# Gathered rows scaled on ScalarE and summed by reductions on VectorE, experts on a ring of three PSUM banks, and new emission weights

## The chip, the cores and the metric

The kernel runs on one core of a Trainium2 chip. Its time is the time of one execution on the device, in microseconds (us). Five instruction queues matter: TensorE (PE, with its weight loads shown apart as PEld), VectorE (DVE), ScalarE (ACT), GpSimd (POOL) and SyncE (SP). Each works strictly in the order in which the program wrote its instructions down, and waits at the first one whose semaphore has not been reached.

## The reference

Eight samples pass through a tower of four layers. A sample is 1025 tokens of 64 numbers (one class token and 64 x 16 patches), in fp32. In the kernel's order:

- front: patch embedding (`tokens`), a phasor memory (`phasor`), a causal attention of four heads of width 16 (`rotary`), a mixture of eight SwiGLU experts (`experts`: for each expert `silu(x w1) * (x w3)` times `w2`, weighted by a top-2 router, added up), a selective state space (`state_space`) and the queries of the next stage (`key_queries`);
- middle: a product-key lookup. For every token and each of eight heads 64 + 64 scores give the best 16 of 4096 table rows per head, with softmax weights `w`; the result is `sum_k w[k] * table[index[k]]` over the 16 rows, each of 128 numbers (a key and a value of 64);
- back: a causal attention of eight heads of width 64 over those keys and values (`heads`), slice attention (`slices`), a second mixture (`moe`), a recurrence and a gated mixture (`gated`), then the store.

## The kernel before, in words

The 1025 tokens stand as nine tiles of 128 (the last holds one token). Three **lanes** work on three samples at a time: the front lane on sample b, the middle lane on b-1, the back lane on b-2. `one_pass` writes one such pass down and ends it with a barrier of all engines. There are ten passes: front alone, front and middle, six with all three lanes (a loop), middle and back, back alone.

**What sets the order.** Each lane is a generator: at every step it writes some instructions on several engines and yields a cost. `merge` always lets the lane with the smallest sum of costs write next, and `paced(weight, stage)` multiplies a stage's costs by a weight (`front_lane`, `back_lane`); `gather_lane` yields 3.0 for each of its first 28 steps and 5.7 after. The costs decide nothing but the order of the instructions in each queue; a lane whose costs add up to less than the others' has all its instructions written before the pass is over.

**The middle lane** (`gather_lane`). `search(job)`, 28 steps per tile, finds the 16 indices and weights of a tile on DVE, while the tile before is gathered. A tile's 8 heads x 16 rows are 32 groups of four rows. POOL starts each row by one indirect DMA (L1646; one index per token, 128 rows of 128 numbers), into `rows`, a ring of 32 row tiles, that is eight groups. One step after POOL's, DVE waits for a group to land and multiplies and adds its four rows into two accumulators (`tensor_scalar` L1768 for the first two of a head, `scalar_tensor_tensor` L1770 for the others); after the fourth group of a head it adds the two into `kv_tile` (L1778). POOL may overwrite a group when DVE has used it, eight groups later. After 32 groups SP stores `kv_tile` to DRAM (L1580).

**The experts** (`experts`). For each half of an expert (85 of 170 hidden units): PE multiplies by w1 (three matmuls over 1152 tokens, L411 by way of `columns`), ACT takes the silu (L1271), PE multiplies by w3 into the same PSUM banks, DVE multiplies the two (L1283); after both halves PE multiplies by w2 (L1261) and DVE weighs and adds the result (L1292, L1295). All of it uses one PSUM region, so each of these steps waits for the one before.

**Attention** (`attention`), in front and back: per tile of queries PE scores (L726), DVE masks and takes maxima (L828, L832), ACT takes exponentials (L787), PE transposes them (L739), ACT copies the transposes out (L798), PE multiplies by the values (L753).

Of the kernel before, what the change touches and what calls it, by code (L numbers as in the profile page):

```python
# [9 lines left out]
ALU = mybir.AluOpType  # L10
# [3 lines left out]
P = 128  # L14
# [222 lines left out]
def build(nc, io, out, n_batch=N_BATCH):  # L237
    ctx = ExitStack()
    with ctx:
# [125 lines left out]
        rows = sb("rows", [P, 2 * TOPK, P])  # L365
        acc = sb("acc", [P, 2, P])
# [849 lines left out]
        def experts():  # L1216
# [4 lines left out]
            w1, w3 = arena.take("w1", [C, 2, 2 * HID0]), arena.take("w3", [C, 2, 2 * HID0])  # L1221
            w2 = arena.take("w2", [HB, 2, 4, C])
            gate, hid = arena.take("gate", [HB, NP]), arena.take("hid", [HB, 2, NP])
            part = arena.take("part", [P, NT, C])
            weights_in0, weights_in1, gate_in, up_in, gated, hid_out, expert_out, weighed, added = front.signals(
                "weights_in0", "weights_in1", "gate_in", "up_in", "gated", "hid_out", "expert_out", "e_weighed", "e_added")
            weights_in = (weights_in0, weights_in1)

            def sync(sp):
                for pair in range(4):  # L1230
                    s = pair % 2
                    if pair >= 2:
                        sp.wait_ge(*expert_out(2 * pair - 2))
                    for dst, src in ((w1, "f_w1"), (w3, "f_w3")):
                        sp.dma_start(dst[:, s], io[src][:, 2 * pair * HID0:2 * (pair + 1) * HID0]
                                     ).then_inc(*weights_in[s].up(16))
                    sp.dma_start(w2[:, s], io["f_w2"][:, 4 * pair:4 * pair + 4]).then_inc(*weights_in[s].up(16))
                    for _ in range(10 if pair >= 1 else 0):
                        yield 0.0

            def tensor(pe):
                for i in range(16):
                    pair, s = i // 4, (i // 4) % 2
                    if i % 4 == 0:
                        pe.wait_ge(*weights_in[s](48 * (pair // 2 + 1)))
                    w = slice((i % 4) * HB, (i % 4 + 1) * HB)
                    if i >= 1 and i % 2 == 0:
                        pe.wait_ge(*weighed(i // 2))
                    elif i >= 1:
                        pe.wait_ge(*hid_out(i))  # L1250
                    columns(R, HB, [(w1[:, s, w], xT[0:C])]).then_inc(*gate_in.up())
                    yield 1.5
                    pe.wait_ge(*gated(i + 1))
                    columns(R, HB, [(w3[:, s, w], xT[0:C])]).then_inc(*up_in.up())
                    yield 1.5
                    if i % 2 == 1:
                        pe.wait_ge(*hid_out(i + 1))
                        for t in range(NT):
                            o = psum[:, R + t * C:R + (t + 1) * C]
                            for j in range(2):  # L1260
                                last = nc.tensor.matmul(o, hid[:, j, t * P:(t + 1) * P], w2[:, s, i % 4 - 1 + j, :],  # L1261
                                                        start=(j == 0), stop=(j == 1))
                        last.then_inc(*expert_out.up())
                        yield 2.0

            def scalar(act):
                for i in range(16):
                    act.wait_ge(*gate_in(i + 1))
                    if i >= 1:
                        act.wait_ge(*hid_out(i))  # L1270
                    nc.scalar.activation(gate[:], psum[0:HB, R:R + NP], ACT.Silu).then_inc(*gated.up())  # L1271
                    yield 1.5
                    yield 0.0
                    if i % 2 == 1:
                        yield 0.0

            def vector(dve):
                for i in range(16):
                    dve.wait_ge(*gated(i + 1))
                    dve.wait_ge(*up_in(i + 1))  # L1280
                    if i >= 2:
                        dve.wait_ge(*expert_out(i // 2))
                    nc.vector.tensor_tensor(hid[:, i % 2, :], gate[:], psum[0:HB, R:R + NP],  # L1283
                                            ALU.mult).then_inc(*hid_out.up())
                    yield 1.5
                    if i % 2 == 1:
                        e = i // 2
                        dve.wait_ge(*expert_out(e + 1))
                        if e:
                            dve.wait_ge(*added(e))  # L1290
                        o = psum[:, R:R + NT * C].rearrange("p (t c) -> p t c", c=C)
                        nc.vector.tensor_tensor(part[:], o, rt_w[:, :, e:e + 1].broadcast_to([P, NT, C]),  # L1292
                                                ALU.mult).then_inc(*weighed.up())
                        dve.wait_ge(*weighed(e + 1))
                        nc.vector.tensor_tensor(flat(x_tok), flat(x_tok), flat(part), ALU.add).then_inc(*added.up())  # L1295
                        yield 1.5
                    yield 0.0

            yield from front.stage(sp=sync, pe=tensor, act=scalar, dve=(vector, 1))
# [249 lines left out]
        def gather_lane(b):  # L1549

            (tile_in, half_in, sims, shifted, exps, search_step, found, acc_even, acc_odd, summed, kv_stored, stood, last_ix,
             last_rows, last_in, last_out) = mid.signals(
                "tile_in", "half_in", "sims", "s_shifted", "exps", "search_step", "found", "acc_even", "acc_odd", "summed",
# [5 lines left out]
            def row(n, k):  # L1559

                return rows[:, n % 8 * 4 + k, :]
# [6 lines left out]
            def sync(sp):  # L1568
                for step in range(steps):
# [6 lines left out]
                    n = step - JOB - 1  # L1576
                    if n >= 32 and n % 32 == 0:
                        t = n // 32 - 1
                        sp.wait_ge(*summed(PKH * (t + 1)))
# [9 lines left out]
            def tensor(pe):  # L1589
                for step in range(steps):  # L1590
# [16 lines left out]
                    if step == JOB + GROUPS + 2:  # L1607
# [12 lines left out]
            def scalar(act):  # L1620
                for step in range(steps):
# [39 lines left out]
            def vector(dve):  # L1661
                step = Steps(dve, search_step)

                def search(job):
# [69 lines left out]
                    if t >= 2:  # L1734
                        for own in (acc_even, acc_odd):
                            dve.wait_ge(*own(64 * (t - 1)))
# [4 lines left out]
                for at_step in range(steps):  # L1741
# [14 lines left out]
                    n = at_step - JOB - 1  # L1756
                    if 0 <= n < GROUPS:
                        t, h = n // 32, n // 4 % PKH
                        dve.wait_ge(*landed[n % 8](64 * (n // 8 + 1)))
                        for k in range(4):  # L1760
                            rank, own = n % 4 * 4 + k, (acc_even, acc_odd)[k % 2]
                            w = wnow[:, t % 2, h, rank:rank + 1]
                            if n or k >= 2:
# [585 lines left out]
```

## Time and profile before

| | |
|---|---|
| median of 2 runs | 14901.38 us (14877.4 to 14925.35) |
| the profiled execution | 14913.78 us, its span 14912.0 us, mean granted TensorE clock 0.583 |
| PE busy | 9637.9 us (65%) |
| DVE busy | 9267.7 us (62%) |
| POOL busy | 8170.2 us (55%), 8204 instructions |
| ACT busy | 2813.9 us (19%) |
| passes (from the barriers) | 942 us front alone; 1424 us front and middle; six of 1736 us; 1416 us middle and back; 715 us back alone |

How to read it: busy times are of instructions that run; an engine that waits for a semaphore is idle. The shares are means over passes with different lanes in them, so what counts is read pass by pass. In the tables by stretch a row names the stretch (us from the span's start), its length, then for PE, PEld, DVE, ACT and POOL the busy us and the number of instructions, then the granted TensorE clock (1.0 is 2.4 GHz, 0.5 is 1.2 GHz), the DMA share and GB/s. In the tables by line a row names line, engine, operation, output<-input and shapes, count, then busy us and mean ns, then the idle time before these instructions and who ended it. In the tables of waits: total us, number of times, the longest.

### The profile page before, as it was taken

To read this page: it belongs to the slowest core of one execution; us is meant where nothing else is said; L and a number is where in the kernel's file an instruction comes from. 1 tells how busy PE (TensorE), PEld (TensorE's weight loads), DVE (VectorE), ACT (ScalarE), POOL (GpSimd) and SP (SyncE) were. 2 spreads that over 40 slices of the span, in tenths; PEclk is the share of its full clock that TensorE was granted. 3 is DMA by queue.
4 is the path that set the end of the run, shared out by engine and by line. 5 is a ranking of instruction groups with operands and counts; after the bars stand their busy time and mean duration, and the time that the engine had idled before them with its cause. 6 is when DMAs were issued, how large, how long until landed. Compare 5 with 4: busy or idle time off the path is not lost. (4 is left out here: it accounts for less than half of the span.)

```text
span 14912.0 us, 128845 instructions
## 1 busy us (share of the span) xinstructions
PE 9637.9 (65%) x33792; PEld 6047.2 (41%) x33792; DVE 9267.7 (62%) x34408; ACT 2813.9 (19%) x4228; POOL 8170.2 (55%) x8204
## 2 busy tenths in 40 slices
PE   5754564776568764788647775687647786454176
PEld 3432332554245542454325542454424543233154
DVE  2166684767666675666846676666756668566523
ACT  1111111222122211221112221222112211111021
POOL 0027774665656654765546656566547655577700
PEclk6575566556665566555665556555665557555556
DMA  0012222221222212221122212222122211232210
GB/s 16 3 34 55 58 55 66 68 61 39 61 64 60 57 36 61 67 58 53 40 66 67 61 37 60 64 61 58 36 61 67 58 53 44 70 73 64 54 38 9
DMA packets 839542, 787.85 MB, mean 53 GB/s; under 512 B 627218, under 2 KB 672115, under 8 KB 838724
## 3 DMA queue, kind: packets, MB, share of 16 engines
q0 software_dynamic: 262400, 537.92, 14.2%
q1 hardware_dynamic: 576358, 241.20, 6.9%
q8 instruction: 282, 4.62, 0.1%
q14 instruction: 502, 4.11, 0.1%
HBM read 688.05 MB, written 90.49 MB: 52 GB/s over the span
## 5 line engine op out<-in xcount | busy, mean ns | idle before, releaser
L1646 POOL DMA_INDIRECT rows<-in_k_table,gidx x8192 | 8161.6, 996 | 5997.9 <-issue 2328.0
L1770 DVE SCALAR_TENSOR_TENSOR acc<-rows,wnow,acc 128x128 f32<-128x128 f32 x7168 | 2062.6, 347 | 923.8 <-DMA rows<-in_k_table,gidx 656.5
L726 PE MATMUL psum<-kT,qT 64*128 64x512 f32 (+10 forms) x2880 | 1658.3, 840 | 669.0 <-DVE part_max L828 606.2
L828 DVE CUSTOM_DVE_ANT_0 probs<-psum,strip 128x512 f32<-128x512 f32 (+5 forms) x1440 | 755.3, 543 | 1711.0 <-PE psum L726 1702.1
L739 PE MATMUL psum<-sb_c_ident,probs 128*128 128x128 f32 (+1 forms) x4320 | 1069.3, 379 | 260.0 <-ACT probs L787 197.4
L411 PE MATMUL psum<-front_xT,w 64*85 64x512 f32 (+1 forms) x1536 | 1006.4, 820 | 254.8 <-DVE hid L1283 100.1
L739 PEld LDWEIGHTS psum<-sb_c_ident,probs 128*128 128x128 f32 (+1 forms) x4320 | 680.8, 207 | 1061.7 <-issue 676.3
L798 ACT COPY turned_probs<-psum 128x512 f32<-128x512 f32 (+3 forms) x1152 | 550.4, 478 | 2875.9 <-PE psum L739 2874.6
L753 PE MATMUL psum<-v_h,turned_probs 128*128 128x65 f32 x4608 | 972.8, 374 | 88.7 <-DVE y_h L858 86.8
L753 PEld LDWEIGHTS psum<-v_h,turned_probs 128*128 128x128 f32 x4608 | 955.4, 300 | 114.1 <-issue 78.5
L726 PEld LDWEIGHTS psum<-kT,qT 64*128 64x128 f32 (+3 forms) x2880 | 439.5, 253 | 1199.1 <-DVE part_max L828 1023.6
L787 ACT ACTIVATE probs<-probs,neg_max 128x256 f32<-128x256 f32 (+8 forms) x864 | 705.9, 817 | 717.2 <-DVE neg_max L832 715.2
L411 PEld LDWEIGHTS psum<-front_xT,w 64*85 64x85 f32 x1536 | 344.2, 243 | 962.9 <-issue 655.7
L1724 DVE TENSOR_TENSOR sim<-sim,cidx 128x800 f32<-128x800 f32 x576 | 572.5, 994 | 19.9
L1725 DVE TENSOR_REDUCE gidf<-sim 128x16 f32<-128x800 f32 x576 | 567.9, 986 | 19.6
L1722 DVE TENSOR_TENSOR sim<-fposf,sb_c_iota 128x800 f32<-128x800 f32 x576 | 567.3, 985 | 9.0
L1614 PE MATMUL psum<-came,last_mix 128*1 128x128 f32 x128 | 29.8, 413 | 833.4 <-DMA came<-in_k_table,last_idx 826.4
L1397 PE MATMUL psum<-u,sb_m_xp 128*128 128x512 f32 x512 | 383.2, 839 | 262.3 <-DVE drive L1439 212.0
L753 PEld LDWEIGHTS psum<-v_all,turned_probs 128*128 128x128 f32 x2304 | 520.3, 324 | 20.5 <-ACT turned_probs L798 19.1
L1261 PE MATMUL psum<-w,hid 85*128 85x64 f32 x2304 | 465.7, 397 | 91.0 <-DVE hid L1283 89.8
L753 PE MATMUL psum<-v_all,turned_probs 128*128 128x17 f32 x2304 | 499.0, 351 | 10.7 <-ACT turned_probs L798 10.7
L1261 PEld LDWEIGHTS psum<-w,hid 85*128 85x128 f32 x2304 | 457.1, 308 | 115.2 <-DVE hid L1283 106.0
(441 smaller groups left out, 14114.1 us busy)
## 6 DMA issues: line engine op xcount, KB each, us to landing
rows<-in_k_table,gidx POOLq DMA_INDIRECT x8192
dram_kv<-kv_tile SPq DMA_DIRECT2D x64, 512.0 KB
q_h<-dram_q SPq DMA_DIRECT2D x128, 256.0 KB
k_h<-dram_kv SPq DMA_DIRECT2D x128, 256.0 KB
dram_qpk<-qpkT SPq DMA_DIRECT2D x32, 576.0 KB
qt<-dram_qpk SPq DMA_DIRECT2D x72, 256.0 KB
dram_y<-y_h SPq DMA_DIRECT2D x64, 288.0 KB, 2.9
y_all<-dram_y SPq DMA_DIRECT2D x8, 2304.0 KB, 11.2
```

The lines of the kernel that those rows point to most:

```text
L411: last = nc.tensor.matmul(psum[0:rows, base + a:base + b], w, d[:, a:b], start=(n == 0), stop=(n == len(pairs) - 1))
L726: nc.tensor.matmul(psum[0:rows, r:r + b - a], qT[part, tile(t)], kT[part, a:b], start=True, stop=True).then_inc(*scored.up())
L739: last = nc.tensor.transpose(psum[0:width, o:o + rows], probs[0:rows, tile(j)], ident[0:rows, 0:rows])
L753: last = nc.tensor.matmul(psum[:, c:c + hd + 1], turned_probs[:, j % 4 * P:(j % 4 + 1) * P], v_of(j), start=(j == 0 and p in (0, 4)), stop ...
L787: nc.scalar.activation(probs[0:rows, 0:COLS[p]], probs[0:rows, 0:COLS[p]], ACT.Exp, bias=hb.neg_max[0:rows, p:p + 1]).then_inc(*exped.up())
L828: nc.vector.tensor_tensor_reduce(hb.probs[p % 2][0:rows, a:b], psum[0:rows, r:r + b - a], mask, 1.0, LOWEST, ALU.add, ALU.max, accum_out=h ...
L1261: last = nc.tensor.matmul(o, hid[:, j, t * P:(t + 1) * P], w2[:, s, i % 4 - 1 + j, :], start=(j == 0), stop=(j == 1))
L1646: nc.gpsimd.indirect_dma_start(out=row(n, k), out_offset=None, in_=io["k_table"], in_offset=bass.IndirectOffsetOnAxis(ap=gidx[:, t % 2, h, ...
L1722: step(nc.vector.tensor_tensor(hot, bc(fposf[:, h, :], [P, TOPK, NPAIR], 2), bc(iota, [P, TOPK, NPAIR], 1), ALU.is_equal))
L1724: step(nc.vector.tensor_tensor(hot, hot, bc(cidx[:, h, :], [P, TOPK, NPAIR], 1), ALU.mult))
L1725: step(nc.vector.tensor_reduce(gidf[:, h, :], hot, AX.X, ALU.add))
L1770: ins = nc.vector.scalar_tensor_tensor(acc[:, k % 2], row(n, k), w, acc[:, k % 2], ALU.mult, ALU.add)
```

## The change

1. **Gather.** ACT waits for a group to land and multiplies its four rows in place by their weights (four `activation` of kind Copy with a per-row scale), one step after POOL's. One step later, after every second group, DVE adds eight rows at once by one `tensor_reduce` over a strided view: the first half of a head into a seventeenth row of the buffer, the second half together with that row into `kv_tile`. `rows` becomes 2 x 17 row tiles. POOL waits at every second group for the reduction that frees two groups. The stores of `kv_tile` and the last token's steps move two steps later.
2. **Experts.** A copy of the activations lies on partitions 64 to 127, so w1 acts on the lower and w3 on the upper rows of the array. The 1152 tokens go in three pieces of 384, 48 units in all; products take three PSUM banks in turn. An expert's product with w2 is written after the second unit of the next expert. The last tile is one row.
3. **Weights.** The costs of the stages change, those of the middle lane to 3.6 and 5.4.

```diff
-        rows = sb("rows", [P, 2 * TOPK, P])
-        acc = sb("acc", [P, 2, P])
+        rows = sb("rows", [P, 2, 17, P])
...
             def tensor(pe):      # experts
+                pe.wait_ge(*copied(1))
+                for u in range(UNITS):
+                    i, c = u // 3, u % 3
...
+                    wait_free(pe, "gate", u)
+                    wait_free(pe, "up", u)
+                    for r, kind, xs, into in ((0, "gate", xT, gate_in), (1, "up", xT_high, up_in)):
+                        o = psum[0:HB, bank(kind, u):bank(kind, u) + W]
+                        nc.tensor.matmul(o, w13[r * C:(r + 1) * C, s, w], xs[r * C:(r + 1) * C, x],
+                                         start=True, stop=True).then_inc(*into.up())
+                    if outs_after(u) is not None:
+                        outs(outs_after(u))
+                        yield 2.0
                     yield 1.5
...
             def scalar(act):     # gather_lane
+                    n = step - JOB - 1
+                    if 0 <= n < GROUPS:
+                        t, h = n // 32, n // 4 % PKH
+                        act.wait_ge(*landed[n % 8](64 * (n // 8 + 1)))
+                        for k in range(4):
+                            ins = nc.scalar.activation(row(n, k), row(n, k), ACT.Copy,
+                                                       scale=wnow[:, t % 2, h, n % 4 * 4 + k:n % 4 * 4 + k + 1])
+                        ins.then_inc(*scaled.up())
...
             def pool(q7):
-                    if n >= 8:
-                        q7.wait_ge(*acc_odd(2 * (n - 7)))
-                        q7.wait_ge(*acc_even(2 * (n - 7)))
+                    if n >= 8 and n % 2 == 0:
+                        q7.wait_ge(*summed(n // 2 - 3))
...
             def vector(dve):
-                                ins = nc.vector.scalar_tensor_tensor(acc[:, k % 2], row(n, k), w, acc[:, k % 2],
-                                                                     ALU.mult, ALU.add)
...
+                    n = at_step - JOB - 2
+                    if 0 <= n < GROUPS and n % 2:
+                        t, h, half = n // 32, n // 4 % PKH, n // 2
+                        dve.wait_ge(*scaled(n + 1))
...
+                        if half % 2:
...
+                            nc.vector.tensor_reduce(kv_tile[:, h, :], rows[:, half // 2 % 2, 8:17].rearrange("p k c -> p c k"),
+                                                    AX.X, ALU.add).then_inc(*summed.up())
+                        else:
+                            nc.vector.tensor_reduce(rows[:, half // 2 % 2, 16, :],
+                                                    rows[:, half // 2 % 2, 0:8].rearrange("p k c -> p c k"),
+                                                    AX.X, ALU.add).then_inc(*summed.up())
...
-                yield 3.0 if step < JOB else 5.7
+                yield 3.6 if step < JOB else 5.4
```

The weights, old to new. Front: tokens 4.0 to 5.5, phasor 3.0 to 2.6, rotary 2.0 to 1.2, its heads 2.0 to 2.2, its output 2.0 to 1.5, experts 4.2 to 3.4, state space 2.1 to 2.3, key queries 1.5 to 1.0. Back: heads 1.6 to 1.9, slices 2.3 to 3.1, moe 1.4 to 1.9, gated 1.4 to 2.1; heads_out (2.6) and recurrence (1.4) stay.

## Rows read from the trace of the kernel before

**Rows 1.** By stretch, columns as above: passes front alone, front and middle, all three.
```profile
0.00:942.00 942.00, 649.95 (x2031) 373.60 (x2031) 261.56 (x534) 150.62 (x212) 0.21 (x4) 0.63 0.06 13
942.00:2366.00 1424.00, 714.30 (x2105) 414.50 (x2105) 963.94 (x3738) 168.75 (x243) 1025.28 (x1025) 0.56 0.23 58
5838.00:7573.00 1735.00, 1198.41 (x4222) 753.33 (x4222) 1155.00 (x4293) 357.13 (x533) 1024.46 (x1025) 0.59 0.23 56
```

**Rows 2.** Waits of POOL in that pass of all three lanes.
```profile
POOL rows L1646 <- DVE acc L1770: 295.2, 104, 18.8
POOL rows L1646 <- issue: 286.0, 914, 1.7
POOL rows L1646 <- DVE gidx L1738: 130.9, 1, 130.9
```

**Rows 3.** Waits of POOL in the pass with front and middle lane.
```profile
POOL rows L1646 <- DVE acc L1770: 7.6, 25, 0.3
```

**Rows 4.** The pass of all three lanes in four stretches.
```profile
5838.00:6723.00 885.00, 655.43 (x2563) 435.67 (x2563) 576.31 (x2553) 216.42 (x350) 522.22 (x531) 0.58 0.26 60
6723.00:7302.00 579.00, 421.58 (x1308) 252.87 (x1309) 402.98 (x1196) 112.45 (x137) 308.57 (x305) 0.58 0.17 45
7302.00:7474.00 172.00, 117.67 (x337) 63.06 (x335) 151.88 (x464) 28.26 (x46) 128.22 (x122) 0.71 0.25 65
7474.00:7573.00 99.00, 3.73 (x16) 1.72 (x16) 23.84 (x81) 0.00 (x0) 65.45 (x70) 0.51 0.26 73
```

**Rows 5.** In order of time on SP: the back lane's store in this pass.
```profile
7301.48 0.40 SPq L2212 DMA_DIRECT2D out<-h_old  x1
```

**Rows 6.** Waits of POOL for DVE in the first of these stretches.
```profile
POOL rows L1646 <- DVE acc L1770: 98.0, 48, 7.9
```

**Rows 7.** Waits of POOL and DVE in the second of these stretches.
```profile
POOL rows L1646 <- DVE acc L1770: 188.7, 45, 18.8
...
DVE part L1292 <- PE psum L1261: 51.6, 8, 17.9
```

**Rows 8.** By line, whole span: the gather's arithmetic on DVE, and three reductions or scans.
```profile
L1770 DVE SCALAR_TENSOR_TENSOR acc<-rows,wnow,acc 128x128 f32<-128x128 f32 x7168 | 2062.6, 347 | 923.8 <-DMA rows<-in_k_table,gidx 656.5 <-issue 216.1 <-DVE sim L1677 5.0
...
L1725 DVE TENSOR_REDUCE gidf<-sim 128x16 f32<-128x800 f32 x576 | 567.9, 986 | 19.6
...
L1448 DVE TENSOR_TENSOR_SCAN state<-decay,drive 128x512 f32<-128x512 f32 x256 | 313.7, 1226 | 14.5 <-DVE drive L1439 3.5 <-issue 2.0
L1768 DVE TENSOR_SCALAR acc<-rows,wnow 128x128 f32<-128x128 f32 x1024 | 256.2, 301 | 294.0 <-DMA rows<-in_k_table,gidx 229.3 <-issue 46.4 <-DVE cidx L1696 2.0
...
L1778 DVE TENSOR_TENSOR kv_tile<-acc 128x128 f32<-128x128 f32 x512 | 151.4, 296 | 55.2 <-DVE acc L1770 0.5
L648 DVE TENSOR_REDUCE back_tmp<-mixed 128x64 f32<-128x512 f32 x144 | 147.5, 1024 | 4.9
```

**Rows 9.** By line, ACT: with a per-row scale, then two without.
```profile
L1425 ACT ACTIVATE decay<-dt,sb_m_A 128x512 f32<-128x512 f32 x256 | 183.1, 721 | 1091.1 <-DVE state L1448 1077.0 <-DVEq L204 11.9
...
L1939 ACT ACTIVATE sw<-sw 128x512 f32<-128x512 f32 x72 | 44.7, 628 | 145.9 <-DVE sw L1961 145.6
...
L1632 ACT ACTIVATE wgt<-wgt 128x128 f32<-128x128 f32 x72 | 22.1, 307 | 147.3 <-DVE wgt L1712 146.5
```

**Rows 10.** Waits of ACT in the pass of all three lanes.
```profile
ACT turned_probs L798 <- PE psum L739: 359.2, 112, 30.9
```

**Rows 11.** In order of time: an expert in the first pass, its parts on PE.
```profile
531.49 4.13 PE L411 MATMUL psum<-front_xT,w 64*85 64x512 f32 x6 [1.54 <-DVE hid L1283]
...
542.48 7.94 PE L1261 MATMUL psum<-w,hid 85*128 85x64 f32 x36 [1.51 <-DVE hid L1283]
```

**Rows 12.** The silu's line in the first pass, first and last start.
```profile
L1271 ACT ACTIVATE gate<-psum x16: 1127/1127/1127, 524.6 to 751.1; 85x1152 f32<-85x1152 f32 x16
```

**Rows 13.** In order of time, last pass: scores of 512, then of 512 and 256 columns.
```profile
14217.40 2.07 PE L726 MATMUL psum<-kT,qT 64*128 64x512 f32 x2
...
14225.20 2.07 PE L726 MATMUL psum<-kT,qT 64*128 64x512 f32 x4
```

More of the change, by code:

```diff
@@ L1236, in sync @@
                                      ).then_inc(*weights_in[s].up(16))
                     sp.dma_start(w2[:, s], io["f_w2"][:, 4 * pair:4 * pair + 4]).then_inc(*weights_in[s].up(16))
-                    for _ in range(10 if pair >= 1 else 0):
+                    for _ in range(16 if pair == 1 else 14 if pair == 2 else 0):
                         yield 0.0
             def tensor(pe):
[L1242 to L1251, printed above, removed]
-                    yield 1.5
[L1253 to L1264, printed above, removed]
@@ new lines, in outs @@
+                def outs(e):
+                    pe.wait_ge(*hid_out(6 * e + 6))
+                    s = e // 2 % 2
+                    wait_free(pe, "most", e)
+                    for t in range(NT):
+                        if t == NT - 1:
+                            last.then_inc(*expert_out.up())
+                            wait_free(pe, "last", e)
+                            o = psum[0:1, bank("last", e):bank("last", e) + C]
+                        else:
+                            o = psum[:, bank("most", e) + t * C:bank("most", e) + (t + 1) * C]
+                        for j in range(2):
+                            last = nc.tensor.matmul(o, hid[:, e % 2 * 2 + j, t * P:min((t + 1) * P, N_TOK)],
+                                                    w2[:, s, e % 2 * 2 + j, :], start=(j == 0), stop=(j == 1))
+                    last.then_inc(*expert_out.up())
@@ new lines, in tensor @@
+                outs(NE - 1)
+                yield 2.0
+            def scalar(act):
+                nc.scalar.copy(xT_high[C:P, :], xT[0:C, :]).then_inc(*copied.up())
+                for u in range(UNITS):
+                    act.wait_ge(*gate_in(u + 1))
+                    if u >= 3:
+                        act.wait_ge(*hid_out(u - 2))
+                    nc.scalar.activation(gate[:, u % 3], psum[0:HB, bank("gate", u):bank("gate", u) + W],
+                                         ACT.Silu).then_inc(*gated.up())
+                    if outs_after(u) is not None:
+                        yield 0.0
+                    yield 0.0
@@ new lines, in vector, with outs @@
+            def vector(dve):
+                def outs(e):
+                    if e:
+                        dve.wait_ge(*added(2 * e))
+                    dve.wait_ge(*expert_out(2 * e + 1))
+                    m = bank("most", e)
+                    nc.vector.tensor_tensor(part[:, 0:NT - 1], psum[:, m:m + 512].rearrange("p (t c) -> p t c", c=C),
+                                            rt_w[:, 0:NT - 1, e:e + 1].broadcast_to([P, NT - 1, C]),
+                                            ALU.mult).then_inc(*weighed.up())
+                    dve.wait_ge(*expert_out(2 * e + 2))
+                    m = bank("last", e)
+                    nc.vector.tensor_scalar(part[0:1, NT - 1], psum[0:1, m:m + C], rt_w[0:1, NT - 1, e:e + 1], None,
+                                            ALU.mult).then_inc(*weighed.up())
+                    dve.wait_ge(*weighed(2 * e + 1))
+                    nc.vector.tensor_tensor(x_tok[:, 0:NT - 1], x_tok[:, 0:NT - 1], part[:, 0:NT - 1],
+                                            ALU.add).then_inc(*added.up())
+                    dve.wait_ge(*weighed(2 * e + 2))
+                    nc.vector.tensor_tensor(x_tok[0:1, NT - 1], x_tok[0:1, NT - 1], part[0:1, NT - 1],
+                                            ALU.add).then_inc(*added.up())
+                for u in range(UNITS):
+                    e, i, c = u // 6, u // 3, u % 3
+                    dve.wait_ge(*gated(u + 1))
+                    dve.wait_ge(*up_in(u + 1))
+                    if u % 6 == 0 and e >= 2:
+                        dve.wait_ge(*expert_out(2 * e - 2))
+                    nc.vector.tensor_tensor(hid[:, i % 4, c * W:(c + 1) * W], gate[:, u % 3],
+                                            psum[0:HB, bank("up", u):bank("up", u) + W], ALU.mult).then_inc(*hid_out.up())
+                    if outs_after(u) is not None:
+                        outs(outs_after(u))
+                        yield 0.0
```

133 lines of the change are left out of this document (59 added, 74 removed).

## The prediction

> **What bounds the kernel now.** I read the passes first, then the queue that is full in them, then the stretches of one pass. Six passes of 1735 us with all three lanes are 10,410 of 14,912 us [rows 1], so they decide. In such a pass no engine is full: PE 1198, DVE 1155, POOL 1024, ACT 357 us busy. But POOL's queue accounts for the whole pass: 1024 us of gathers, 286 us between them, 131 us until the first indices are there, and 295 us in which it waits for DVE to free a group of rows [rows 1, 2]; together 1736. With front and middle lane alone that last wait is 7.6 us and the pass is 1424 us [rows 1, 3]. So **only the 295 us can be won**, and a pass cannot go below about 1440 us while 1024 gathers take 1.28 us each.
>
> Where POOL starves: 98 us in the first stretch (885 us, the eight attention heads), 189 us in the second (579 us: experts, slices, state space), together 287 of 295 [rows 4, 6, 7]. At 7301 us the back lane stores and is done [rows 5]; then POOL runs nearly without stalls, and in the last 99 us PE has 4 us of work and DVE 24 [rows 4]. The reader should see a pass that is too full in its middle and empty at its end. DVE, late in the middle, is what POOL waits for; its busy share is 65, 70, 88 and 24% in the four stretches.
>
> **Why it is uneven, from the code.** A lane's costs, summed over its stages, say how much of the others is written beside it. Before: front 1437, back 1237, middle 28 x 3.0 + 262 x 5.7 = 1577. So the back lane's last instruction stands at 78% of the middle lane, and the last (1577 - 1437) / 5.7 = 25 groups stand alone. After: front 1508 (its experts' own costs go from 66 to 89, times 3.4), back 1517 (heads 818 to 971, slices 208 to 281, moe 69 to 94, gated 59 to 89, the rest as before), middle 28 x 3.6 + 262 x 5.4 = 1516. All three end together. This is order, not time.
>
> **The parts.**
>
> *DVE loses the multiply-adds and gets reductions.* Removed per pass: (2062.6 + 256.2 + 151.4) / 8 = 309 us [rows 8]. Added: 64 reductions of 1024 elements and 64 of 1152, with their eight or nine values 512 bytes apart. No row has this. The nearest has eight values 256 bytes apart: 1024 ns for 512 elements, 2.0 ns each; a contiguous one of 800 takes 986, 1.23 each; the scan, as a dear one, 1226 for 512, 2.4 each [rows 8]. For 64 x 2176 elements these give 279, 171 and 333 us. I take 260: the strided row, less some of its fixed part, which scaling counts twice. So DVE gains only 49 us (from 138 gained to 24 lost). The hidden products go from 16 to 48 instructions; 32 more fixed parts of some 0.15 us (986 - 800 x 1.04 ns) are 5 us back. Net 44: DVE's work becomes 1111 us.
>
> The Trainium skill (VectorE: DVE Perf Modes, The perf-mode tier table) gives a reduction the 1x rate whatever its view, and its rules for kernel authors call it the slowest operation of the engine. By one element per 0.96 GHz cycle the reductions would be an estimated 145 us plus fixed parts, and the pass some 130 us shorter than in my sum; the strided row, at twice that per element, speaks against it.
>
> *ACT gets 1024 scalings per pass.* One of 128 elements takes 307 ns, and a per-row scale adds 721 - 628 = 93 ns at 512 elements [rows 9]: 0.40 us, 410 us per pass (314 without the 93). ACT goes from 357 to about 770 us of a pass twice as long. I cost that at nothing, covered by ACT's idle time; a rival below prices it without that cover. DVE's waits for rows, (656.5 + 229.3) / 8 = 111 us per pass [rows 8], become ACT's; most lay at the empty end, so I count no gain for them alone.
>
> *New waits.* DVE now waits for ACT at each of 128 reductions, and behind it stand its maxima for both attentions, for which PE's next scores wait. POOL waits once per two groups instead of twice per group, and its groups come free one to two steps (5 to 10 us) later out of eight (41 us): nothing, while DVE is less than six groups late. The store of `kv_tile` stands two steps later on SP, with the next query tile and the heads' loads behind it; DVE needs it two steps after (about 10 us) instead of three. Its issue moves, nothing is added; from 0 to 5 us at each of 8 stores, I take 0. The last reduction, with POOL's last row behind nothing new, adds about 3 us to each pass's end, within the rounding. The expert weights are as many DMAs as before.
>
> *Experts.* In the first pass a half takes (751.1 - 524.6) / 15 = 15.1 us, eight experts 242 us [rows 12]: two products of 4.13 us, half of an 7.94 us output product [rows 11], and waits in between, each step for the last. After, a unit has 384 columns of both: 4.13 / 3 = 1.4 us if the two halves of the array work together, and they do elsewhere: scores of 512 columns take 2.07 us, and 512 with 256 on the other half take 2.07 too [rows 13]. Then a silu of 384, (1127 - 307) / 1024 = 0.8 ns per element over 0.31 [rows 9, 12], 0.5 us, before the next pair finds its bank: 2.0 us with handovers. 48 x 2.0 + 8 x 7.94 = 160, with the copy 165: 77 us saved; if the halves don't overlap, 48 x 2.76 + 64 = 196, 46 saved. I take 70 in the first pass. In the full passes it shortens PE's share, but DVE still waits for each output product, written right ahead of it as before (51.6 us [rows 7]), so no separate term there.
>
> *The even order.* This is the largest term. With 1111 us of DVE work spread evenly, a full pass runs at one DVE share. I take 70%, that of the second stretch, where all three lanes were present and POOL starved (the first has 65% with POOL idle for its first 131 us; 88% was reached beside the front lane alone): 1111 / 0.70 = 1587 us, **148 us less per pass**. The first stretch says about the same by POOL: after its start it fed 531 gathers in 754 us [rows 2, 4], 1.42 each; 1024 take 1454, with 131 and an end of 15 a pass of 1600. Ends: 1440 (POOL's floor, a share of 77%) and 1709 (65%).
>
> **Sum**, against the profiled execution: span 14,912 - 6 x 148 - 70 = 13,954; the two passes with two lanes are POOL's already and stay, the last too. The execution lies 2 us over its span, the median 12 under the execution: **13,945 us**, 6.4% less.
>
> **Rivals.**
> - *POOL's floor.* If the evened order lets DVE keep up (a contiguous price for the reductions would help), passes of about 1450: 14,912 - 6 x 285 - 70 = 13,130. For it: with two lanes the stall is gone at a DVE share of 964 / 1424 = 68% [rows 1, 3]. Against: all three lanes and PE's 1198 us must fit into it. Chance 0.11.
> - *The middle stays full.* By the costs the experts now stand at 862 to 1166 and the slices at 1030 to 1311 of 1516: still side by side, where POOL lost 189 us [rows 7]. If that stays and only the 98 us of the heads' stretch [rows 6] are won, 14,912 - 6 x 98 - 70 = 14,254. For it: DVE's 8 us wait for each output product is unchanged. Against: the experts now last 304 / 5.4 = 56 groups instead of 276 / 5.7 = 48, the slices 52 instead of 37. Chance 0.17.
> - *ACT late (the slower side).* ACT waited 112 times, 3.2 us each, for transposes of PE [rows 10]. A scaling that stands behind such a wait is late, the reduction behind it holds DVE, and DVE's maxima hold PE. At all 128 reductions this is 410 us per pass against 148 won: 14,912 + 6 x 262 - 70 = 16,410. It decides from 148 / 128 = 1.2 us per reduction on; a loss of 2% needs 1.65 us, half of the reductions. For it: before, the multiply-adds depended on DMA alone; ACT follows PE closely. Against: the scaling is written a whole step ahead. Chance of slower 0.11, of within 2% (a third to a half of the reductions) 0.08. By the Trainium skill (ScalarE: Activation LUTs, Rules for kernel authors) a multiplication belongs on VectorE; the rows agree that ACT is the dearer one, 0.40 against 0.30 us.
> - *Not what it says.* The reductions cost 333 and the order, being no schedule, moves the stall elsewhere: some 14,850. Chance 0.05.
>
> **Numbers.** My forecast has 0.48, with a range of its own from 13,400 to 14,400. Faster by over 2% (below 14,603; about what the two runs, 0.3% apart, can tell with room): 0.48 + 0.11 + 0.17 = 0.76; same 0.13; slower (above 15,199) 0.11. The range goes from 13,200, just over POOL's floor, to 14,900, the case where ACT eats the gain.
>
> **What would show it.** Right: full passes near 1590 us, POOL's wait for DVE down from 295 to about 150, PE and DVE at work until the barrier, the store of the back lane in the pass's last tenth, reductions near 2 us, the two expert products starting together. Wrong: DVE idle before reductions for ACT (the third rival), POOL's wait unchanged though the end is filled (the second), or a larger share of stalls at the experts.

## The result, and the profile after

The changed kernel takes **14,328.62 us** (two runs, 14,326.5 to 14,330.75) against 14,901.38: a ratio of 0.9616, 95% interval 0.9549 to 0.9682. The forecast was 13,945, in a range of its own from 13,400 to 14,400: of 956 us that were to be gained 573 came, and the time lies 71 us inside the slow end of that range. The profiled execution has a span of 14,324.7 us, 587 less than before. By passes: 860 us front alone (before 942), 1452 front and middle (1424), six of 1650 (1736), 1416 middle and back (1416), 695 back alone (715). So the six full passes gave 6 x 86 = 514 us, the first 82, the last 20, and the second took 28 back. The last 20 can't be credited to the change. Alone in its pass the back lane has the same instructions in every kernel of this study, and that pass took between 694 and 723 us. Its shortest and its longest, here and in the later kernel `adds_early`, differ in PE's busy time and in the mean granted clock (0.62 and 0.58):

```profile
13630.30:14324.70 694.40, 494.32 (x2117) 334.19 (x2117) 193.87 (x558) 166.22 (x273) 0.00 (x0) 0.62 0.11 23
13390.60:14113.60 723.00, 532.05 (x2117) 358.60 (x2117) 193.91 (x558) 166.65 (x273) 0.00 (x0) 0.58 0.10 22
```

By stretch, columns as in [rows 1]: passes front alone, front and middle, all three.

```profile
0.00:860.00 860.00, 590.46 (x2031) 342.90 (x2031) 266.81 (x581) 157.14 (x245) 0.20 (x4) 0.64 0.06 14
860.00:2313.00 1453.00, 671.36 (x2105) 392.56 (x2105) 927.33 (x2827) 488.10 (x1302) 1034.25 (x1025) 0.55 0.21 56
5613.00:7263.00 1650.00, 1111.98 (x4222) 715.50 (x4222) 1118.62 (x3384) 695.75 (x1617) 1019.79 (x1025) 0.61 0.23 59
```

Waits of POOL in that full pass, which answer to [rows 2]:

```profile
POOL rows L1710 <- issue: 300.5, 981, 1.7
POOL rows L1710 <- DVE gidx L1801: 194.0, 1, 194.0
POOL rows L1710 <- DVE kv_tile L1828: 72.8, 21, 8.1
POOL rows L1710 <- DVE rows L1831: 62.3, 20, 8.8
```

The wait for DVE (the stall) fell from 295 to 72.8 + 62.3 = 135 us, and DVE is now busy for 1119 / 1650 = 68% of the pass. But the wait for the first indices grew from 131 to 194. In order of time, the end of the pass at 7263 us shows why: POOL's last gather, then on SP the back lane's store, which answers to [rows 5]:

```profile
7180.42 0.94 POOL L1710 DMA_INDIRECT rows<-in_k_table,gidx  x1 [0.30 <-issue]
7183.79 0.94 POOL L1718 DMA_INDIRECT came<-in_k_table,last_idx  x1 [2.42 <-DMA rows<-in_k_table,gidx]
```

```profile
7257.93 0.39 SPq L2267 DMA_DIRECT2D out<-h_old  x1
```

Before, the back lane was done 272 us ahead of the barrier and POOL worked to the end. Now the lanes work to the end and POOL is done 78 us ahead of it. Those 78 us are counted into its next wait for indices, which still ends some 116 us into the pass. So a full pass now adds up as 116 to the first gather, 1020 + 300 of gathers and the gaps between, 135 of waiting for DVE, 78 of idle end: 1649.

By line, the whole span: the scaling on ACT, the two reductions and the experts' two products, which answer to [rows 8, 9, 11].

```profile
L1695 ACT ACTIVATE rows<-rows,wnow 128x128 f32<-128x128 f32 x8192 | 2575.5, 389 | 1569.3 <-DMA rows<-in_k_table,gidx 1555.1
...
L1828 DVE TENSOR_REDUCE kv_tile<-rows 128x128 f32<-128x1152 f32 x512 | 1080.9, 2111 | 313.3 <-ACT rows L1695 173.0
...
L1831 DVE TENSOR_REDUCE rows<-rows 128x128 f32<-128x1024 f32 x512 | 969.2, 1893 | 273.0 <-ACT rows L1695 147.3
...
L1298 PE MATMUL psum<-front_xT,w 64*85 64x384 f32 x768 | 524.9, 779 | 557.5 <-ACT gate L1313 261.0
...
L1298 PE MATMUL psum<-xT_high,w 64*85 64x384 f32 x768 | 530.9, 786 | 0.0
```

The reductions take (1080.9 + 969.2) / 8 = 256 us per pass, forecast 260; a scaling takes 0.39 us, forecast 0.40. The second product of the experts never waits after the first (0.0 us of idle time): the pair starts together. The rows below stand in order of time in the first pass, at a granted clock of 0.50. A product shows as two records, one behind the other (192 records for the 96 products of a pass), so a unit is four records. Units start at 530.21, 532.42 and 534.64, one every 2.2 us; the forecast was 2.0:

```profile
530.21 0.91 PE L1298 MATMUL psum<-front_xT,w 64*85 64x384 f32 x1 [0.63 <-ACT gate L1313]
530.22 0.93 PE L1298 MATMUL psum<-xT_high,w 64*85 64x384 f32 x1
530.91 0.84 PE L1298 MATMUL psum<-front_xT,w 64*85 64x384 f32 x1
530.95 0.84 PE L1298 MATMUL psum<-xT_high,w 64*85 64x384 f32 x1
532.42 0.90 PE L1298 MATMUL psum<-front_xT,w 64*85 64x384 f32 x1 [0.63 <-ACT gate L1313]
...
534.64 0.91 PE L1298 MATMUL psum<-front_xT,w 64*85 64x384 f32 x1 [0.63 <-ACT gate L1313]
```

### The profile page after: what moved, and what is told of

Its sections match the earlier page's. It is cut to its first block and busy times, and to the rows that moved or that the text cites. A ratio compares the mean times of both kernels' runs of the same rounds, so it can differ in the third digit from the quotient of the medians.

```text
span 14324.7 us, 127441 instructions
## 1 busy us (share of the span) xinstructions
PE 9013.3 (63%) x33792; PEld 5752.2 (40%) x33792; DVE 8973.5 (63%) x27112; ACT 5477.8 (38%) x12847; POOL 8160.7 (57%) x8204
## 5 line engine op out<-in xcount | busy, mean ns | idle before, releaser
L1695 ACT ACTIVATE rows<-rows,wnow 128x128 f32<-128x128 f32 x8192 | 2575.5, 389 | 1569.3 <-DMA rows<-in_k_table,gidx 1555.1
L725 PE MATMUL psum<-kT,qT 64*128 64x512 f32 (+11 forms) x2880 | 1649.4, 835 | 743.9 <-DVE part_max L827 664.7
L738 PE MATMUL psum<-sb_c_ident,probs 128*128 128x128 f32 (+2 forms) x4320 | 1072.0, 381 | 626.6 <-ACT turned_probs L797 395.5
L1828 DVE TENSOR_REDUCE kv_tile<-rows 128x128 f32<-128x1152 f32 x512 | 1080.9, 2111 | 313.3 <-ACT rows L1695 173.0
L738 PEld LDWEIGHTS psum<-sb_c_ident,probs 128*128 128x128 f32 (+2 forms) x4320 | 685.9, 208 | 1428.9 <-issue 999.0
L1831 DVE TENSOR_REDUCE rows<-rows 128x128 f32<-128x1024 f32 x512 | 969.2, 1893 | 273.0 <-ACT rows L1695 147.3
L786 ACT ACTIVATE probs<-probs,neg_max 128x768 f32<-128x768 f32 (+8 forms) x864 | 705.4, 816 | 620.5 <-DVE neg_max L831 616.1
L1298 PE MATMUL psum<-front_xT,w 64*85 64x384 f32 x768 | 524.9, 779 | 557.5 <-ACT gate L1313 261.0
L1283 PE MATMUL psum<-w,hid 85*128 85x64 f32 (+1 forms) x2304 | 459.0, 392 | 119.6 <-DVE hid L1347 116.0
L1298 PE MATMUL psum<-xT_high,w 64*85 64x384 f32 x768 | 530.9, 786 | 0.0
```

The source lines that it names most:

```text
L725: nc.tensor.matmul(psum[0:rows, r:r + b - a], qT[part, tile(t)], kT[part, a:b], start=True, stop=True).then_inc(*scored.up())
L738: last = nc.tensor.transpose(psum[0:width, o:o + rows], probs[0:rows, tile(j)], ident[0:rows, 0:rows])
L786: nc.scalar.activation(probs[0:rows, 0:COLS[p]], probs[0:rows, 0:COLS[p]], ACT.Exp, bias=hb.neg_max[0:rows, p:p + 1]).then_inc(*exped.up())
L1298: nc.tensor.matmul(o, w13[r * C:(r + 1) * C, s, w], xs[r * C:(r + 1) * C, x], start=True, stop=True).then_inc(*into.up())
L1695: ins = nc.scalar.activation(row(n, k), row(n, k), ACT.Copy, scale=wnow[:, t % 2, h, n % 4 * 4 + k:n % 4 * 4 + k + 1])
L1828: nc.vector.tensor_reduce(kv_tile[:, h, :], rows[:, half // 2 % 2, 8:17].rearrange("p k c -> p c k"), AX.X, ALU.add).then_inc(*summed.up())
```

## The experiments

Twelve kernels, each timed in turns with the kernel before on the same chip; ratios are to that. The kernel before took 14,891.61 to 14,908.67 us on the chips of these runs, so times from different tables compare to about 0.1%. Passes are those of all three lanes unless said otherwise; a stall is POOL's wait for DVE to free rows. Where the experts and the weights are taken apart, the experts' weight is refitted, so that the front lane's sum of costs stays what the weights mean it to be. In the three kernels with new weights and the old gather `gated` has 1.9 instead of 2.1; the back lane's costs then add up to about 1508 instead of 1517, and no run tells what this alone does.

**The three parts, one at a time.**

```
weights_alone: before.py with after's costs (front_lane, back_lane, 3.6 / 5.4);
               paced(4.63, experts()), gated 1.9
experts_alone: before.py with after's experts(); paced(3.1, experts())
gather_alone:  before.py with after's gather_lane() and before's costs
old_weights:   after.py with before's costs; paced(3.1, experts())
```

> The kernel before with the new costs alone (the old experts get 4.63 so that their stage keeps its total of 304; gated 1.9). Theory A, the even order gives most of the 573 us: 14,400 to 14,600, POOL's wait for DVE in a full pass from 295 to below 190 us, and POOL done some 50 to 80 us before the pass ends. Theory B, the new gather gives most: 14,750 to 14,900, the wait still above 240. Theory C, the parts need each other: within 100 us of before.

> The kernel before with the new experts alone, old costs (experts 3.1). All theories: the first pass 80 us shorter. A: each full pass 0 to 30 us shorter, so 14,650 to 14,820. If the serial experts were what held DVE in the middle of a pass: 40 us or more per pass, below 14,580.

> The kernel before with the new gather alone, old costs, old experts. Theory A: DVE is 50 us per pass lighter, so 14,650 to 14,850. Theory B: 14,400 to 14,550. If the late ACT of the third rival costs more than it saves: above 14,950, with DVE waiting over 60 us per pass for the scaled rows.

> The changed kernel with the old costs (experts 3.1, so that their stage keeps its old total of 276). Theory A: the first pass keeps its 80 us, the full passes lose little of the 1736: 14,600 to 14,800, the last 90 us of a pass again nearly empty. Theory B: 14,350 to 14,500. Theory C: 14,750 or more.

| kernel | us | ratio (95%) | full pass | first pass | stall |
|---|---|---|---|---|---|
| before, same chip | 14,894.78 | 1 | 1736 | 942 | 295 |
| weights alone | 14,606.74 | 0.9806 (0.979 to 0.9823) | 1683 | 944 | 161 |
| experts alone | 14,608.64 | 0.981 (0.9793 to 0.9826) | 1698 | 862 | 253 |
| gather alone | 14,984.99 | 1.0064 (1.0044 to 1.0085) | 1748 | 944 | 304 |
| experts and gather (old weights) | 14,724.87 | 0.989 (0.9873 to 0.9906) | 1718 | 860 | 276 |

Alone, the weights give 288 us and the experts 286; both together, without the gather, 554 of the change's 573 (next table). The experts' 286 are 80 us in the first pass and 38 per full pass, which the prediction had at nothing. **With the old weights the gather costs time**: 90 us alone, 116 on top of the experts. The even order alone (weights) cuts the stall by 134 us, of which 53 arrive in the pass; POOL is then done 103 us ahead of the barrier:

```profile
POOL rows L1646 <- DVE acc L1770: 160.6, 96, 14.5
```

In the stall of gather alone one sees no relief although DVE has some 39 us per pass less to do:

```profile
POOL rows L1652 <- DVE kv_tile L1770: 171.6, 32, 17.2
POOL rows L1652 <- DVE rows L1773: 132.6, 26, 14.4
```

This is the third case on record for that run: above 14,950 us, with DVE waiting over 60 us per pass for scaled rows. It waits 97:

```profile
DVE kv_tile L1770 <- ACT rows L1637: 51.6, 8, 8.4
DVE rows L1773 <- ACT rows L1637: 45.5, 6, 7.9
```

But 69 of the 97 lie in the last 99 us of the pass, where ACT itself waits 63 us for rows to land; there DVE waited 66 us for the same rows before. So most of these waits were there before as waits for DMA, and they hardly explain the stall.

**Without the gather, and with a shorter end.** `FRONT_SHARE` and `BACK_SHARE` multiply all costs of their lane; below 1 that lane is written earlier.

```
no_gather:       before.py with after's experts() and costs, gated 1.9
ends_early:      after.py,  FRONT_SHARE, BACK_SHARE = 0.95, 0.95
no_gather_early: no_gather, FRONT_SHARE, BACK_SHARE = 0.95, 0.95
```

> The kernel before with the new experts and the new costs, and the old gather on DVE (gated 1.9). If the parts simply add (weights alone -53 us per full pass, experts alone -38): full passes near 1645, 14,280 to 14,360, and the new gather is worth nothing. If the new gather pays once the order is even: 14,430 or more, DVE's busy time back at 1155 us per pass and POOL's wait for DVE above 160.

> The changed kernel with the costs of front and back lane times 0.95, so that they end some 14 groups ahead of the middle lane. Theory A: POOL, eight groups ahead of DVE, is done 78 us before the pass ends and idle; with this the idle end shrinks to 20 to 40 us at the price of some stalls: full passes 1600 to 1630, 14,030 to 14,210. If the end is only where unavoidable work of front and back comes out: POOL's wait grows by as much as the end shrinks, 14,300 to 14,400.

> The kernel before with the new experts and the new weights, the old gather, and both shares at 0.95; to be read against the changed kernel with shares of 0.95 (full pass 1631 us, 14,187 us). Theory (scaling on ACT with reductions takes only 36 us off DVE per pass, and this is worth some 5 us of a pass in any order): the full pass is about 1636 us and the time about 14,230. Rival (the idle end of 78 us hid what the new gather is worth): without that end the old gather pays for its 36 us of DVE work in full, a pass of about 1665 us and 14,400 in all.

| kernel | us | ratio (95%) | full pass | stall | POOL's idle end |
|---|---|---|---|---|---|
| after | 14,328.62 | 0.9616 (0.9549 to 0.9682) | 1650 | 135 | 78 |
| no gather | 14,354.38 | 0.9631 (0.9608 to 0.9654) | 1655 | 133 | 92 |
| after, shares 0.95 | 14,187.48 | 0.9513 (0.9488 to 0.9539) | 1631 | 188 | 12 |
| no gather, shares 0.95 | 14,098.64 | 0.9471 (0.945 to 0.9492) | 1617 | 174 | 4 |

Writing the two lanes 5% earlier removes the idle end: 66 us. 53 of them come back as stall, and the pass gains 19 (the second pass, 1427 after 1452, another 25). With the old gather 88 us of end go, 41 come back as stall, and the pass gains 39. The idle end was therefore a real but partial loss; I read the rest of it as work that costs a stall wherever it is written.

At even lanes the gather is worth nothing that can be told apart: without it the time is 26 us longer, well within both intervals. In the second pair both readings that stood on record fell: with the old gather and the short end the pass is 14 us *shorter* than with the new one. The old gather with shares of 0.95 has 35 us more DVE work per pass and is the faster kernel, by 89 us on the medians and by 63 by the two ratios, whose intervals just touch (0.9488 and 0.9492); this row, and the same pass with the new gather:

```profile
5522.00:7139.00 1617.00, 1114.63 (x4214) 715.03 (x4214) 1153.64 (x4343) 395.93 (x591) 1024.22 (x1025) 0.61 0.24 61
```

```profile
5550.00:7181.00 1631.00, 1110.15 (x4222) 715.74 (x4222) 1119.10 (x3381) 696.58 (x1617) 1024.49 (x1025) 0.61 0.23 60
```

With the new gather ACT does 301 us more. What goes with that is in the waits of the other engines. First DVE's and PE's with the old gather, then with the new one:

```profile
DVE probs L828 <- PE psum L726: 188.2, 69, 21.4
...
DVE drive L1497 <- PE psum L1455: 23.9, 9, 5.5
...
PE psum L1299 <- ACT gate L1314: 17.8, 13, 6.9
...
PE psum L739 <- ACT turned_probs L798: 8.9, 15, 2.3
```

```profile
DVE probs L827 <- PE psum L725: 202.7, 76, 21.5
DVE drive L1496 <- PE psum L1454: 36.9, 9, 16.7
DVE kv_tile L1828 <- ACT rows L1695: 21.2, 7, 8.3
DVE rows L1831 <- ACT rows L1695: 10.1, 4, 5.5
...
PE psum L1298 <- ACT gate L1313: 21.8, 16, 5.3
PE psum L738 <- ACT turned_probs L797: 17.4, 16, 5.7
```

Added over all lines of such a pass, DVE's waits for ACT and DMA together go from 100 to 131 us, its waits for PE from 295 to 331, and PE's for ACT (its queue included) from 82 to 105. DVE has 35 us of work less (1153.6 - 1119.1) and, in a pass 14 us longer, 48 us of idle time more. The same three sums rise in each of the other pairs that differ in the gather: DVE for ACT and DMA by 19 to 50 us, DVE for PE by 26 to 47, PE for ACT by 20 to 32. They rise at even lanes too, where no time is lost, so they go with the gather but do not by themselves prove what costs the time.

**Cheaper sums, and where the scaling stands.** Instead of a reduction over eight rows, a tree of additions of whole rows: 4 + 4, 2 + 2, (1 + 1), and the last with row 17.

```
adds:         after.py; for each half of a head, in place of tensor_reduce:
  add(tensor_tensor(buf[:, lo:lo+4], buf[:, lo:lo+4], buf[:, lo+4:lo+8], ALU.add))
  add(tensor_tensor(buf[:, lo:lo+2], buf[:, lo:lo+2], buf[:, lo+2:lo+4], ALU.add))
  ...
adds_early:   adds, FRONT_SHARE, BACK_SHARE = 0.95, 0.95
adds_earlier: adds, FRONT_SHARE, BACK_SHARE = 0.91, 0.91
adds_late:    adds_early; additions and store of kv_tile two groups later
```

> The changed kernel with each reduction replaced by contiguous additions of 512, 256 and 128 elements (three for the first half of a head, four for the second). By the rows of the kernel before (684 ns for 512 contiguous elements, 296 for 128) 1.39 and 1.69 us instead of 1.89 and 2.11: DVE loses 59 us per pass. If DVE's busy time is what a full pass is made of: minus 50 to 85 us per pass, 13,820 to 14,030. If waits between the engines are: less than 20 us per pass, above 14,200.

> The changed kernel with both later edits: tree additions instead of reductions, and the shares of front and back lane at 0.95. Theory (three even lanes cost DVE a stall wherever their work is written; taking the idle end away gives most of it back as stall, as it did with the reductions, 52 of 65 us): the end falls from 82 to about 13 us, POOL's wait for DVE rises from 84 to about 135, a full pass 1606 us, the pass of front and middle 1430, in all about 14,060 us. Rival (with 57 us less DVE work per pass there is room, so the shorter end is a gain as it stands): the stall stays near 90, a full pass about 1560, in all about 13,790 us.

> The same with both shares at 0.91. Theory: no idle end is left to take, front and back lane only stand denser beside the first nine tenths of the middle lane, as before the change; POOL's wait grows by 5 to 15 us over the 0.95 version, so a full pass of about 1615 us and some 14,110 us in all. Rival (room is left on DVE): no more stall than at 0.95 and the same time within 0.3%.

> The tree additions with shares of 0.95, and the additions (with the store of kv_tile) written two groups later, so that a scaling on ACT has two more steps before DVE needs it. In the version without this, DVE waits 33 us per pass for ACT's scaling; 21 of it in the last eighth, where ACT itself waits for DMA. Theory (these waits are POOL's own pace come back: ACT waits for rows that POOL gathered late): DVE's waits for ACT fall below 10 us, but each pair of groups comes free some 10 us later, so the pass stays within 10 us of 1613 and the time within 0.5% of 14,097. Rival (ACT late: DVE waiting there holds PE and with it the lanes): the pass is 25 to 35 us shorter, the time about 13,910.

| kernel | us | ratio (95%) | full pass | DVE busy | stall | idle end |
|---|---|---|---|---|---|---|
| adds | 14,203.68 | 0.953 (0.9507 to 0.9553) | 1625 | 1062 | 84 | 81 |
| adds, 0.95 | 14,097.01 | 0.946 (0.944 to 0.9479) | 1613 | 1063 | 136 | 8 |
| adds, 0.91 | 14,499.86 | 0.9731 (0.9713 to 0.975) | 1678 | 1062 | 211 | 11 |
| adds, 0.95, two groups later | 14,107.89 | 0.9467 (0.9438 to 0.9496) | 1610 | 1064 | 124 | 13 |

By line, the additions of `adds`:

```profile
L1832 DVE TENSOR_TENSOR rows<-rows 128x512 f32<-128x512 f32 x1024 | 708.3, 692 | 633.2 <-ACT rows L1695 339.6 <-issue 254.3 <-ACTq L204 8.6
L1833 DVE TENSOR_TENSOR rows<-rows 128x256 f32<-128x256 f32 x1024 | 436.4, 426 | 35.0
L1836 DVE TENSOR_TENSOR rows<-rows 128x128 f32<-128x128 f32 x512 | 151.0, 295 | 17.6
L1835 DVE TENSOR_TENSOR rows<-rows 128x128 f32<-128x128 f32 x512 | 151.0, 295 | 17.6
L1836 DVE TENSOR_TENSOR kv_tile<-rows 128x128 f32<-128x128 f32 x512 | 149.7, 292 | 17.4
```

Together 1596.4 / 8 = 200 us per pass instead of 256. The 57 us shorten the pass by 25 at even lanes and by 18 at 0.95: DVE's work is worth a third to under a half of itself. That lies between the two readings on record for `adds` (50 to 85 us, or less than 20), nearer the second. At 0.95 the end and the stall moved as the theory had it (136 forecast 135; 8 forecast 13), and the rival, in which the short end is a free gain, is out.

At 0.91 both readings fell: the pass is 65 us longer. Front and back are now done early again:

```profile
5660.00:7253.00 1593.00, 1092.66 (x4206) 699.66 (x4206) 1046.62 (x3671) 677.02 (x1554) 985.68 (x968) 0.61 0.23 59
7253.00:7338.00 85.00, 3.73 (x16) 1.73 (x16) 15.18 (x34) 20.12 (x64) 53.96 (x58) 0.50 0.20 54
```

The back lane's store is issued at 7252.72; in the 85 us after it DVE has 15 us of work. It is the shape of before [rows 4]. So the lengths decide steeply, and not evenly to both sides: an idle end of POOL of some 80 to 90 us costs 12 to 39 (12 here, 19 and 39 in the two pairs above), one of the lanes of 85 us costs 65.

Two groups later changes nothing that can be told apart (1610 against 1613). It shows two things. Rows that come free some 10 us later cost no time that can be seen here, which speaks against the later release as the reason why the gather is dear. And DVE's waits for the scaling fell only from 33 to 25 us (under 10 was expected), so most of what that run was to take away stayed; what the direct waits cost is left open by it.

**The two halves of the array.**

```
one_half: after.py; w13 as [C, 2, 2, 2 * HID0], both products on rows 0 to 63, no copy of xT
```

> The changed kernel with both expert products on the lower 64 rows of the array, nothing else. If the two halves work together in the changed kernel: each of 384 pairs of products takes 1.4 us longer, the first pass grows by 30 to 60 us and full passes by 10 to 50: 14,420 to 14,680. If the ring alone brought the experts' gain: first pass within 15 us, 14,310 to 14,400.

14,512.22 us, ratio 0.9733 (0.9708 to 0.9758): 184 us more than with the halves side by side on the medians. PE's busy time in a full pass goes from 1112 back to 1195 us (before 1198), the pass from 1650 to 1673, the first from 860 to 882 (30 to 60 more were expected). Of the 83 us of PE time 66 are these products (129 us on one half, 63 on both); the other 17 are the remaining products, the same in both kernels, at a mean granted clock of 0.59 instead of 0.61. 23 us arrive in the pass.

So two halves at work together are not the main gain of the new experts in the first pass: 22 of its 82 us. The other 60 come with one half too, which fits steps that by the code no longer wait for each other on one PSUM region. In order of time in the first pass, at a granted clock of 0.50, fourteen records (seven products) on one half:

```profile
529.62 9.16 PE L1296 MATMUL psum<-front_xT,w 64*85 64x384 f32 x14
```

That is 0.65 us a record, 1.31 for two; with both halves the next pair of records starts 530.91 - 530.21 = 0.70 us after the first. A unit's two products so take 1.4 us instead of 2.6.

## Why the prediction was right, and where not

- **What bounds the kernel: right about where to look.** A pass is POOL's start, gathers, stall and end in every kernel of the study, but such a sum can be written for any queue and doesn't prove that its stall sets the time. Here 160 us less of stall made the pass 86 shorter; most of the rest became idle end. The shortest full pass took 1610 us; none came near POOL's floor of 1440.
- **The even order: the step that failed is "1111 us of DVE work" divided by "70%".** It gave 148 us per pass; 86 came. The division holds two terms. Evening alone, with DVE's old 1155 us, would by the same division be 1736 - 1155 / 0.70 = 86 us; the weights alone gave 53. The rest, 44 / 0.70 = 63 us, is DVE's net gain turned into time; the gather alone cost 12, and at even lanes it gave 5 (1655 to 1650). Work taken from DVE does not shorten the pass by more than itself: 57 us less with the additions gave 18 to 25.
- **How the miss looks in the changed kernel.** The stall came out as forecast (135 for about 150), the back lane's store too (5 us ahead of the barrier), and DVE's share is 68%. What "all three end together" left out is POOL's idle end: POOL runs up to eight groups ahead of DVE, so where the lanes' orders end together it ends first, here by 78 us; the cross-check from the first stretch had 15. The shares of 0.95 show how little of this end was lost time: 66 us of it went, 53 came back as stall, 19 were won. The pass of front and middle, priced as unchanged, grew by 28 us in the same way (POOL done 33 us ahead of the barrier instead of 10), and 25 of these went with the shares.
- **The gather: the gain did not come, and the sign depends on the order.** Its prices were right (reductions 256 for 260, scalings 0.39 for 0.40 us, DVE 1119 for 1111). As time it was +90 and +116 us with the old weights, +63 to +89 at shares of 0.95, where the intervals just touch, and -26 in the change as it stands, where they overlap. Its cover was named, "ACT's idle time", but an idle queue is still one that works in order, and the waits of DVE and PE for ACT rose in every pair. The third rival named ACT, but at a price that never came: it put 410 us of DVE waiting for scalings into a pass, and there are 7 in the changed kernel (4.4 + 2.8), 31 with the shares of 0.95, 97 in gather alone, most of them waits for DMA before. That the scalings hold up the silus and copies behind them on ACT is how I read the rows; no run moved them alone, and the cause stays open.
- **Experts: right in the first pass, missed in the full ones.** 82 us for 70 in the first. "No separate term" in the others was wrong: 38 us each with the old weights. With the experts alone DVE's wait for the output product, taken as unchanged, fell from 51.6 us [rows 7] to 31.4 (24.8 in the changed kernel), and all of its waits for PE from 355 to 296 us; PE was busy 79 us less. In the first pass the forecast had 46 us without the two halves at work together and 31 from them; the runs have 60 and 22.
- **In sum, per full pass:** 33 too much for the order, 75 too much for the gather, 38 too little for the experts. The three alone add up to 53 + 38 - 12 = 79 of the 86 us; the other 7 come only with all of them. The term that was too small hid a third of the two that were too large: that the time still fell into the range of 13,400 to 14,400 is in part luck.
- **Rivals.** POOL's floor: no. The middle stays full: its time of 14,254 is nearer the result (75 us off) than mine (384 off), but not its mechanism: it kept the 189 us of stall [rows 7], and the whole pass now has 135. ACT late on the slower side, and not what it says: no, though the gather by itself, with the old weights, is slower by 0.6%.

The fastest kernels are two that can't be told apart: the old gather with new experts, new weights and shares of 0.95 (14,098.64), and the tree additions with the same shares (14,097.01), both 5% under the kernel before and 1.6% under the change.

## What to carry to other kernels

Where costs only set the order of writing, let the lane with the fullest queue (here the middle lane, with POOL's gathers) end last by a little, and search the others' share in small steps: written 5% earlier they gained 0.7 to 1.8%, written 9% earlier they lost 2%. Work taken off a busy engine that no stage keeps full is worth a part of itself, here a third to under a half. If it goes to another engine's queue, look for what now waits behind it there. A part that pays by the sums of busy times should be run alone and on top of the others: of this change, one of three parts lost time under the old order, and gave nothing that can be told apart under the new one.

## What the runs showed of the hardware

- A reduction whose eight or nine values lie 512 bytes apart takes 1893 ns for 1024 elements and 2111 for 1152: (2111 - 1893) / 128 = 1.7 ns per element, and some 150 ns fixed. The one of 512 elements 256 bytes apart, 1024 ns [rows 8], lies on the same line. Additions over whole rows read 1024 elements for 512 results in 692 ns and 512 for 256 in 426, so (692 - 426) / 256 = 1.04 ns per result. The Trainium skill (VectorE: DVE Perf Modes, The perf-mode tier table) gives a reduction in fp32 the 1x rate and makes no exception for a strided view. The contiguous one of 800 elements in 986 ns [rows 8] fits 1.04 ns per element and some 150 ns fixed; the strided ones do not.
- Two fp32 products of 64 rows and 384 columns, one on each half of the array, run side by side: their records start within 0.04 us of each other, a pair of records every 0.70 us instead of 1.31 on one half, both at a granted clock of 0.50. A pair of products so takes 1.4 us instead of 2.6, slightly less than twofold.
- A pass with the same instructions throughout took 694 to 723 us in fourteen kernels, at mean granted clocks from 0.62 to 0.58. A gain of 20 us in one such pass is no evidence.
